# Where a last MLP stands beside the first non-local exponentials, and what waits ahead of it

### What does this kernel compute?

```python
t = layernorm(x.reshape(B, 32, 1024).transpose(0, 2, 1), pe_g, pe_b)
for i, shift in enumerate((0, 4)):            # two Swin blocks, windows of 8 x 8, 8 heads of 4 channels
    h = layernorm(t, n1g, n1b)                # rolled by -shift, cut into 16 windows of 64 tokens
    q, k, v = split_heads(h @ qw + qb)
    a = softmax(q @ k.T * SCALE + bias + mask)
    t = t + unwindow(a @ v @ pw + pb)
    t = t + gelu(layernorm(t, n2g, n2b) @ f1w + f1b) @ f2w + f2b
x = t.transpose(0, 2, 1).reshape(B, 32, 32, 32)
# non-local block, over all 1024 tokens of an image
xf = x.reshape(B, 32, 1024)
g = einsum('bcn,oc->bno', xf, Wg) + bg
f = softmax(einsum('bnc,bcm->bnm', xf.T, xf))
y = einsum('bnm,bmo->bno', f, g)
out = einsum('oi,bihw->bohw', Wz, y.T) + bz + x
```

### What was edited?

In the last attention unit the row maxima of the non-local block leave the places between the closing score products, and stand behind the sums. The non-local exponentials start at step 20 in place of 16, two to a step, until they are 13 steps behind the row maxima. The last MLP takes its products at steps 9, 11, 15 and 19 (before: 11, 13, 16 and 21), and each step from 9 to 19 gets one more product of constants, 128x128, into an unused bank (`keep_clock`). In the units with `k == 0` the sums are issued in two halves around the variances, and ScalarE takes the logarithm ahead of its copy of the sums. With `k == 1` VectorE normalises before the row maxima. With `k == 3` the fourth score product of the next unit stands ahead of the sums, and ScalarE copies the values between exponentials 2 and 3. GpSimd sets the constant rows of three images in the prologue, and of one in unit 10 (before: four in unit 10). In the prologue the second embedding's product comes earlier, and five products of constants are added.

```diff
         def aligned(h):
-            return ps[:, 2 + h, :]
+            return ps[:, 2, :]
...
-            def sums(u):
+            def sums(u, images=range(IMGS)):
...
-                for i in range(IMGS):
+                for i in images:
...
                     max_scores(u + 1, 2)
+                    max_scores(u + 1, 3)
                     sums(u)
                     queries_keys(u + 2, False)
-                    max_scores(u + 1, 3)
...
                         centred(pe, 2 + 2 * blk, pair, (xa, xb)[blk])
-                    sums(u)
-                    if k == 0:
+                        sums(u, range(0, 2))
                         variances(pe, 2 + 2 * blk, pair)
-                    elif k == 1:
+                        sums(u, range(2, IMGS))
+                    else:
+                        sums(u)
+                    if k == 1:
...
                 for i in range(IMGS):
                     if i == 2 and k == 2:
                         inverse_sums()
+                    if i == 2 and k == 3:
+                        values(u + 1, True)
                     exps(u, i)
-                if k == 3:
-                    values(u + 1, True)
...
                     squares(act, n, pair)
+                    logs(act, n, pair)
                     sums_copy(u)
-                    logs(act, n, pair)
...
                 else:
                     spread(u + 1)
+                if k == 1:
+                    normalised(dve, 2 + 2 * blk, pair, (xa, xb)[blk], hn)
...
-                        if k == 1:
-                            normalised(dve, 2 + 2 * blk, pair, (xa, xb)[blk], hn)
                     maxima(u + 1, at)
...
-        LEAD = 16
+        FIRST, LAG = 20, 13
...
-        AHEAD = 10
-        CENTRE_AT, VARY_AT, EXPAND_AT, CONTRACT_AT = 11, 13, 16, 21
-        NORM_AT, MLP_AT = 15, 22
-        THIRD_BANK_AT = 26
+        AHEAD = 9
+        CENTRE_AT, VARY_AT, EXPAND_AT, CONTRACT_AT = 9, 11, 15, 19
+        NORM_AT, MLP_AT = 14, 20
+        THIRD_BANK_AT = 24
+
+        def started(step):
+            return min(max(2 * (step - FIRST), 0), max(step - LAG, 0))
+
+        def due(step):
+            return range(started(step), started(step + 1))
...
                     if step < SCORES:
                         max_scores(step)
-                    if 0 <= e < SCORES:
-                        exp_scores(e)
...
+                    if step < FIRST:
+                        keep_clock(5, 1)
+                    for e in due(step):
+                        if e < SCORES:
+                            exp_scores(e)
...
             for blk in range(2):
                 gains(pool, blk)
-            bias_by_query(pool)
-            pool.wait_ge(s_rest, 16)
-            weights_pool(pool, 0)
...
+            pool.wait_ge(s_gain, 2)
+            zero_rows(range(0, 2))
+            pool.wait_ge(n_zero, 4)
+            bias_by_query(pool)
+            pool.wait_ge(s_byr, 1)
+            zero_rows(range(2, 3))
+            pool.wait_ge(s_rest, 16)
+            pool.wait_ge(n_zero, 6)
+            weights_pool(pool, 0)
...
             fold_tensor(1)
+            centred_aligned(pe, 1)
             pe.wait_ge(s_ln[0], 2)
             variances(pe, 0, 1)
+            keep_clock(0, 5)
             pe.wait_ge(s_fold, 2)
-            centred_aligned(pe, 1)
...
-                exp_scores(u, middle=lambda: ahead(0, 1), third=lambda: ahead(2, 3))
+                exp_scores(u)
                 project(u - 1)
-                ahead(4)
+                ahead(0, 1)
                 sums(u)
-                ahead(5, 6, 7, 8)
+                ahead(2, 3, 4, 5, 6)
+                project(u)
+                ahead(7)
                 nl_rows(0)
-                project(u)
-                ahead(9)
+                ahead(8)
...
             denominators(TOTAL - 2)
+            residual(dve, TOTAL - 2)
             for m in range(3):
                 maxima(m)
-            residual(dve, TOTAL - 2)
-            maxima(3)
-            maxima(4)
             denominators(TOTAL - 1)
-            for m in range(5, 9):
+            for m in range(3, 7):
                 maxima(m)
             residual(dve, TOTAL - 1)
-            maxima(9)
+            for m in range(7, AHEAD):
+                maxima(m)
```

More of the change, by code:

```diff
@@ L667, in exp_scores @@
                         third()
-            def sums(u):
+            def sums(u, images=range(IMGS)):
                 b = u % 2
[L671 to L674, removed]
-                for i in range(IMGS):
+                if images[0] == 0:
+                    pe.wait_ge(a_exp, 4 * u + 4)
+                    pe.wait_ge(a_vx, u + 1)
+                    after(pe, a_nd, u)
+                    after(pe, a_res, done["projected"])
+                for i in images:
                     for e in range(2):
@@ L680, in sums @@
                                                   ex[:, b, i, WTOK * h:WTOK * h + WTOK], start=(e == 0), stop=(e == 1))
-                mm.then_inc(a_pv, 1)
-                done["summed"] += 1
+                if images[-1] == IMGS - 1:
+                    mm.then_inc(a_pv, 1)
+                    done["summed"] += 1
             def project(u):
@@ L802, in exps, with values @@
                 nc.scalar.activation(ex[:, u % 2, i, :], ps[:, EXP_BANKS[i], :], ACT.Exp).then_inc(a_exp, 1)
-            def values(u, spread_ahead=False):
+            def values(u, keys_ahead=False):
                 b = u % 2
@@ L807, in values @@
                 after(act, a_pv, u - 1)
-                if spread_ahead:
-                    act.wait_ge(a_qx, u + 1)
+                if u == 0:
+                    act.wait_ge(a_qx, 1)
+                elif keys_ahead:
+                    act.wait_ge(a_kbd, keys_shared(u))
                 for w in range(2):
@@ L929, in spread @@
                 dve.wait_ge(a_k32, u + 1)
-                after(dve, a_vx, u)
+                after(dve, a_vx, u + 1 if u > 0 and keys_by_vector(u) else u)
                 after(dve, a_s, 4 * u - 4)
@@ L1236, in build @@
         SUMS_LAG, COPY_AT, FINISH_AT = 3, 11, 14
-        STEPS = SCORES + LEAD + FINISH_AT + 4
-        AHEAD = 10
-        CENTRE_AT, VARY_AT, EXPAND_AT, CONTRACT_AT = 11, 13, 16, 21
-        NORM_AT, MLP_AT = 15, 22
-        THIRD_BANK_AT = 26
+        STEPS = SCORES + LAG + FINISH_AT + 4
+        AHEAD = 9
[6 more added lines that the diff above has]
+            return range(started(step), started(step + 1))
         py = ps[:, 7, :]
@@ L1278, in max_scores @@
                     pe.wait_ge(a_red, 4 * TOTAL)
+                if m == 2:
+                    pe.wait_ge(a_exp, 4 * TOTAL)
                 if m == THIRD_BANK_AT:
@@ L1294, in values @@
                 pe.wait_ge(n_cr, 2 * i + 1)
+                after(pe, n_nd, 2 * i - 1)
                 if i == 0:
@@ L1326, in finish @@
                 pe.wait_ge(n_y, u + 1)
-                if u % 2 == 0:
-                    pe.wait_ge(n_gv, min(u // 2 + 2, IMGS))
+                pe.wait_ge(n_gv, u // 2 + 1)
                 pe.wait_ge(n_cr, min(u + 3, PARTS))
@@ L1339, in rest @@
                 for step in range(AHEAD, STEPS):
-                    e = step - LEAD
                     if step == CENTRE_AT:
@@ L1352, in rest @@
                         max_scores(step)
-                    if 0 <= e < SCORES:
-                        exp_scores(e)
-                    if (q := one_of(e - SUMS_LAG - QUEUED + 1, QUEUED, 2 * PARTS)) is not None:
-                        sums(q // 2, q % 2)
+                    if step < FIRST:
[3 more added lines that the diff above has]
+                            exp_scores(e)
+                        if (q := one_of(e - SUMS_LAG - QUEUED + 1, QUEUED, 2 * PARTS)) is not None:
+                            sums(q // 2, q % 2)
+                        if (u := one_of(e - FINISH_AT, BLOCKS, PARTS)) is not None:
+                            finish(u)
                     if (u := one_of(step - ROWS_AT, BLOCKS, PARTS)) is not None and u > 0:
@@ L1360, in rest @@
                         values(i)
-                    if (u := one_of(e - FINISH_AT, BLOCKS, PARTS)) is not None:
-                        finish(u)
             return max_scores, max_rows, rest
@@ L1423, in rest @@
                         maxima(step)
-                    for part in range(2):
-                        if (u := one_of(step - LEAD - FINISH_AT - 1 - 2 * part, BLOCKS, PARTS - 1)) is not None:
-                            invert_sums(u, part)
+                    for e in due(step):
+                        for part in range(2):
+                            if (u := one_of(e - FINISH_AT - 1 - 2 * part, BLOCKS, PARTS - 1)) is not None:
+                                invert_sums(u, part)
                 finish_last(PARTS - 1)
@@ L1449, in copy_result @@
                 nc.scalar.activation(nd2[:, u % 2, :], ps[:, 0, 0:2 * P], ACT.Copy).then_inc(n_nd, 1)
+            squares_last(act)
             shift_rows(0)
```

(13 more changed lines are left out.)

### What did one profiled run look like?

The page is one execution under the profiler, slowest core; times in us unless marked ns, Lnnn a source line. Parts: engine busy times, 40 slices in busy tenths (PEclk is TensorE's granted clock), DMA queues, the critical chain, the costliest instruction groups (busy, mean ns, idle before and its releaser), DMA issues. The chain is left out here.

```text
span 254.3 us, 8072 instructions; the slowest of 8 cores (245.2 to 254.3 us)
## 1 busy us (share of the span) xinstructions
PE 214.9 (85%) x3202; PEld 117.2 (46%) x3202; DVE 162.0 (64%) x332; ACT 169.8 (67%) x417; POOL 119.4 (47%) x169
## 2 busy tenths in 40 slices
PE   1779999998899777899678769967989999999981
PEld 1356465665634434635335342544433655555320
DVE  3147889989748678638478284738356778787212
ACT  2374588988986777986657686423167677777960
POOL 4314388878468557449738250833100931011120
PEclk9985599999999999999999897979559999999998
DMA  6536200000005111000021000350300442000000
GB/s 149 145 85 166 59 4 4 4 3 3 4 3 142 25 44 45 4 3 3 0 45 42 5 4 0 83 147 22 85 0 0 125 125 80 28 11 15 11 13 21
DMA packets 7809, 11.14 MB, mean 44 GB/s; under 512 B 1468, under 2 KB 3676, under 8 KB 7772
## 3 DMA queue, kind: packets, MB, share of 16 engines
q1 hardware_dynamic: 6524, 8.26, 13.1%
q0 software_dynamic: 768, 1.57, 2.4%
q10 hardware_dynamic: 480, 0.79, 1.1%
HBM read 3.26 MB, written 1.05 MB: 17 GB/s over the span
## 5 line engine op out<-in xcount | busy, mean ns | idle before, releaser
L1024 POOL TENSOR_TENSOR kbx<-k,cst 64x1024 fp32r<-64x1024 f32 (+1 forms) x32 | 57.8, 1810 | 27.0 <-ACT k L787 22.9
L1384 DVE TENSOR_REDUCE m<-ps 128x1 f32<-128x512 f32 x64 | 41.0, 678 | 21.4 <-PE ps L1267 21.3
L946 DVE TENSOR_REDUCE mneg<-ps 128x8 f32<-128x512 f32 x64 | 41.5, 686 | 18.4 <-PE ps L635 17.9
L1267 PE MATMUL ps<-rop,lop 127*128 127x512 f32 (+1 forms) x128 | 43.2, 457 | 4.7 <-DMA rop<-lo 2.2
L802 ACT ACTIVATE ex<-ps 128x512 f32<-128x512 f32 x64 | 33.4, 599 | 10.2 <-PE ps L665 10.2
L1466 ACT ACTIVATE ex<-ps 128x512 f32<-128x512 f32 x64 | 34.5, 604 | 5.9 <-PE ps L1267 5.9
L1267 PEld LDWEIGHTS ps<-rop,lop 127*128 127x128 f32 (+1 forms) x128 | 23.5, 203 | 23.1 <-DVE m L1384 7.9
L635 PE MATMUL ps<-kbx,qm 128*128 128x512 f32 x64 | 25.8, 466 | 3.5 <-ACT qm L796 1.3
L1036 POOL TENSOR_TENSOR ots<-nd,rden 128x256 f32<-128x256 f32 x16 | 11.7, 729 | 30.3 <-ACT rden L832 28.7
L933 DVE SCALAR_TENSOR_TENSOR qx<-ps,folds,cst 128x512 f32<-128x512 f32 x32 | 22.4, 741 | 0.0
L665 PE MATMUL ps<-bst,keyhot 128*128 128x512 f32 x64 | 22.1, 460 | 0.0
(11 more groups left out here) (130 smaller groups left out, 324.2 us busy)
## 6 DMA issues: line engine op xcount, KB each, us to landing
kbx<-byr SPq DMA_DIRECT2D x4, 256.0 KB, 3.6
kbx<-bmq SPq DMA_DIRECT2D x4, 256.0 KB, 3.2
kbx<-bmq SPq DMA_DIRECT2D x8, 128.0 KB, 3.3
rop<-hi SPq DMA_DIRECT2D x16, 64.0 KB, 2.4
lop<-hi POOLq DMA_DIRECT2D x16, 64.0 KB, 2.2
xa<-x_dram ACTq DMA_DIRECT2D x4, 128.0 KB, 6.5
byk<-biases_dram SPq DMA_DIRECT2D x4, 128.0 KB, 5.8
rop<-lo SPq DMA_DIRECT2D x8, 64.0 KB, 2.3
```

The source lines that it names most:

```text
L946: nc.vector.tensor_reduce(mneg[:, u % 2, NH * t:NH * t + NH], ps[:, 2 + at % 2, :].rearrange("p (h m) -> p h m", h=NH), AX_X, ALU.max, neg ...
L1024: nc.gpsimd.tensor_tensor(pairs(kbx, b, a)[r, ws], k32[r, b, ws].unsqueeze(2).broadcast_to([64, count, NH, WTOK]), head8[r].unsqueeze(1).u ...
L1267: return nc.tensor.matmul(out, lhs[:, i, nb * P:(nb + 1) * P], rhs[:, i, h * HALF:(h + 1) * HALF], start=True, stop=True)
L1384: nc.vector.tensor_reduce(m16[:, i % 2, nb, half:half + 1], max_bank(m), AX_X, ALU.max).then_inc(n_red, 1)
```

### What were the times without the change?

| | before |
|---|---|
| median of 3 runs | 254.36 us (253.93 to 255.93) |
| the profiled execution, its own time | 256.18 us |
| its span, slowest core (core 1) | 254.3 us |
| spans of the 8 cores | 245.2 to 254.3 us |
| granted TensorE clock, mean of core 1 | 0.924 |
| busy in the span: TensorE / VectorE / ScalarE / GpSimd | 214.9 / 162.0 / 169.8 / 119.4 us |
| TensorE busy in 200 to 230 us | 30.0 of 30.0 us |
| TensorE busy in 165 to 180 us | 11.1 of 15.0 us |

### Did it help?

New time over old: 0.9924, so faster.

| | before | after |
|---|---|---|
| median, 20 runs of each, taken in turn | 255.76 us | 253.53 us |
| ratio after / before | | 0.9924 (95% interval 0.9897 to 0.995) |
| the profiled execution, its own time | 256.18 us | 251.93 us |
| spans of the 8 cores | 245.2 to 254.3 us | 247.9 to 250.1 us |
| granted clock, mean of the slowest core | 0.924 | 0.967 |

A forecast was written before the change was run, and what follows sets the result against it. TensorE was taken to limit the non-local stretch, a chain of waits the joint before it. About 4.5 us there plus 1 to 3 us in attention made 6.5 us, so 248.0 us, range 243.5 to 253.0.

The forecast's parts named there:

- 4.5 us in the joint and behind it: Last attention unit to the end: first non-local exponential 6.5 us earlier, less 3.1 us for catching up, plus perhaps 1 us.
- 2 us in the attention part: Attention units: normalisation moved into VectorE's idle time, earlier variances and shorter late memsets were to bring 1 to 3 us.
- 3.4 us forecast for the joint: Between last attention unit and non-local stage: first exponential 6.5 us earlier, at about 185 us, less 3.1 us of TensorE catch-up.
- The last unit's closing products start 3.2 us earlier, and that passes on: Issued ahead of two waiting row maxima, they gain about 3.2 us, passing through sums and projection to the centring, about 174.5 us.
- The MLP chain of 13.8 us gets down to 10 or 11: From centring to first non-local exponential: fillers and fixed steps shorten 13.8 us, much of it at clock 0.50, to 10-11 us.
- Six exponentials in arrears cost 3.1 us: Non-local stage: before had about six exponentials more behind it at the same row maximum; they cost 3.1 us of TensorE.
- Three exponentials fewer alone at the end give 1 us: Kernel's end: three fewer exponentials stand alone there, which gives back perhaps 1 us.
- The attention part brings 1 to 3 us through the normalisation, the variances and the memsets: Attention units: the 2.37 us normalisation moves into VectorE's idle time; with earlier variances and shorter late memsets, 1 to 3 us.
- The way to the other side: Joint: fillers fail, chain stays 13.8 us or longer, catch-up stretches; all gain lost, about 258 us; slower by over 1%: 0.08.

### Why was the prediction wrong?

248.0 us was forecast, a gain of 6.5 us: 4.5 us in the joint and behind it, 2 us in the attention part. The direction was right, the measured gain was 0.8%. The main cause of the small outcome: the change removes 5.4 us ahead of unit 14, above all a fall of the clock, and gives 3.7 us back in the non-local stage, because its exponentials stand only 13 steps behind the row maxima. With the distance put back to 16, together with two waits at which no idle time of TensorE in the row maxima 32 to 63 had ended, the kernel took 247.73 us, ratio 0.9721 in place of 0.9924.

From unit 14 to the end the medians of the stages add up to 94.1 us before, 97.8 us after, and 94.3 us after with the distance at 16. So two steps failed by a like amount. The 3.4 us forecast for the joint (6.5 less 3.1) brought nothing even with the distance of before. And the short distance, which stood in the sum only as a gain of 1 us, cost 3.5 us net.

**The last unit's closing products start 3.2 us earlier, and that passes on: right at its place, wrong behind it.** They start 0.66 us behind the products ahead of them, before 3.97 us. From the first exponential of unit 14 to the last of unit 15 every core needs 9.8 us, before 14.8 us. But the row maxima behind it pace the stage, and they start when the transfer of the low halves lands, with either order: VectorE takes the first one 11.1 us behind the start of unit 14 before, 10.8 us after, and 10.7 us with the old order in the changed kernel. To the end of maximum 31 it is 48.4 us from unit 14 in the changed kernel and 46.3 us in the one before; with distance 16 it is 46.5 us. So the joint as a whole brought nothing over before. With the old order in the changed kernel it was 49.9 us: the new order is worth 1.5 us at these steps.

**The MLP chain of 13.8 us gets down to 10 or 11: wrong.** It took 16.26 us on the slowest core, as its products now wait for their steps and the first exponential for step 20. The 13.8 us were also those of a slow core: from the last MLP's squares to the first exponential the kernel before took 11.9 us there and 8.7 us in the median, the changed kernel 14.2 us in the median. The fillers didn't hold the clock either: it was 0.71 in the mean from 170 to 180 us on that core, and every core had a fall to 0.5 somewhere between 160 and 176 us. That length, however, isn't what sets the end: with the old steps and distance 16 squares to first exponential took 9.2 us, with the new ones 14.3 us, and the spans are 245.2 and 244.4 us in the median.

**Six exponentials in arrears cost 3.1 us:** no such price shows at the end. With the distance of 16, the first exponential at step 20 and two to a step, it is 46.5 us from unit 14 to row maximum 31; with the first at step 16 and none to catch up it is 46.4 us. The account was kept from a point that doesn't set the end.

**Three exponentials fewer alone at the end give 1 us: right, 1.3 us (19.3 to 18.0 us).** What the sum left out, at nothing and without a reason, is the price of that. Ahead of a part's first exponential a row of maxima has to be transposed (step 10), copied and sent. At 0.9 us to a step, a distance of 13 leaves three steps or 2.7 us, a distance of 16 six steps or 5.4 us. The fifth part's transfer alone took 3.35 to 4.58 us from its issue to its landing in the 8 cores. It follows four loads of tokens and a store; the other rows landed in 1.6 to 1.7 us. With the distance of 16, where the loads go out longer ahead of it, it took 2.5 to 3.5 us, and nothing waited. Row maxima 32 to 63 took 31.4 us in place of 28.5 us, in every core 30.7 us or more. The code shows this neighbourhood before any run: 13 - 10 steps against what the row's path needs; only the tail's gain was counted.

```profile
212.13 2.35 PE L1281 MATMUL ps<-rop,lop 128*128 128x512 f32 x5 [1.83 <-DMA rop<-cr]
```

That is TensorE's timeline on core 1 of the changed kernel: idle for 1.83 us in a stretch that had been without a gap. The window around it, 210 to 215 us, and that of core 2 with the distance of 16 (columns: window and length, busy time of TensorE, its weight loads, VectorE, ScalarE, GpSimd, then granted clock, DMA share, GB/s):

```profile
210.00:215.00 5.00, 3.17 (x10) 1.53 (x13) 2.43 (x5) 2.07 (x4) 0.46 (x2) 0.73 0.08 22
```

```profile
210.00:215.00 5.00, 5.00 (x37) 2.16 (x39) 5.00 (x10) 4.25 (x9) 1.07 (x3) 1.00 0.03 6
```

On cores 1 and 7 the clock fell behind that idle time (0.73 in this window), and they took 33.5 and 33.2 us for the stage. TensorE's direct wait for that row is 0.6 to 1.8 us in a core. That isn't all: the cores that waited least, 0.6 us, still took 2.2 us more for the stage than with the distance of 16. Rows that landed in 1.7 us held up TensorE's weight load too, by 0.35 to 0.38 us. How the rest divides between the refilling behind these waits, the clock and other neighbours at the short distance wasn't tried. With the row's transposition and copy one step earlier the stage took 31.2 us in the median, and 29.4 us in the one core where no product waited for the row; with its transfer from ScalarE's queue it took 33.3 us.

**The attention part brings 1 to 3 us through the normalisation, the variances and the memsets: too small, and the wrong term in front.** It brought 5.4 us: 1.1 us to unit 12, which no run takes apart, and 4.3 us from unit 12 to 14. The normalisation alone put back left 18.3 us there (changed kernel 18.8, before 23.1). The sums in one piece again, with ScalarE's logarithm behind its copy, took 21.0 us and brought the low clock back in five cores. Ahead of such a fall stands idle time of TensorE within the variances and for the logarithm, in the kernel before on core 1:

```profile
140.92 0.37 PE L317 MATMUL ps<-sq,cst 32*32 32x128 f32 x2 [1.48 <-issue]
142.07 1.12 PE L647 MATMUL ps<-qx,k 32*64 32x512 f32 x16 [0.78 <-ACT lnv L388]
```

The changed kernel still has up to 1.5 us of idle time near this place, but not the second wait behind it, and keeps its clock. So these two edits are worth 2.2 us of the 4.3 us. The rest no run shows by itself: in the kernel before, four of the five cores had a second fall between 153 and 159 us, which no core has in the changed kernel or with the sums alone put back. Both put back at once wasn't tried.

In the kernel before, the window from 139 to 158 us (same columns), first of core 0, then of core 1:

```profile
139.00:158.00 19.00, 16.74 (x298) 8.69 (x297) 12.63 (x27) 15.39 (x38) 10.43 (x10) 1.00 0.07 16
```

```profile
139.00:158.00 19.00, 14.42 (x206) 6.99 (x204) 10.19 (x18) 13.06 (x30) 6.82 (x5) 0.82 0.05 11
```

Core 0 kept the full clock and took 18.4 us from unit 12 to 14, core 1 had 0.82 and took 23.0 us. The profile of the slowest core showed a fall that three of eight cores didn't have; a comparison of the cores would have shown the largest term. The 2.37 us of the normalisation, which the prediction took for its length, was 0.69 us after the change. Before, GpSimd worked on `kbx` beside it, and it didn't after:

```profile
148.81 4.22 POOL L1024 TENSOR_TENSOR kbx<-k,cst 64x1024 fp32r<-64x1024 f32 x2 [3.24 <-ACT k L787]
148.89 2.37 DVE L402 TENSOR_TENSOR hn<-xb,rs 128x512 f32<-128x512 f32 x1
```

The Trainium skill says in "GPSIMD Engine Reference", "1. Specifications", that GpSimd shares its SBUF interfaces with VectorE and contends with VectorE instructions with two SBUF inputs. This normalisation has two, and the pair 2.37 and 0.69 us agrees. But company alone isn't enough: in the three cores of the kernel before that kept their clock it took 0.68 us, as in core 0, where `kbx` began 0.09 us behind it:

```profile
145.54 0.68 DVE L402 TENSOR_TENSOR hn<-xb,rs 128x512 f32<-128x512 f32 x1
```

So the long one came together with the fall of the clock: the five cores that had it took 2.32 to 2.38 us, and there `kbx` was under way first.

**The way to the other side** named in the prediction, fillers that don't hold the clock and a chain that stays as long, came true in its condition, and the price did not: with the distance at 16 the longer MLP chain cost nothing at the end (94.3 us from unit 14, before 94.1 us). The loss came from the steps behind it.

### What carries over to other kernels?

When a pipeline is drawn closer together, count at its new distance what has to travel in between (here a transposition, a copy and a transfer of over 3 us), before counting what the shorter tail gives back; the same change with a distance of 16 was another 2.0% faster, and 3.5 us of that stand in the stages that the distance touches. A gain at one engine's wait reaches the end only if the wait that paces the next stage moves too: here that was a transfer, and 4.7 us at the exponentials became 1.5 us at row maximum 31. In a program on several cores look at the cores apart before costing a stage: the slowest core's profile can show a fall of the clock that others don't have, and removing the idle time ahead of it can be the largest term.

### What did the runs show of the hardware?

- A fall of the clock comes and goes between cores of one execution with the same program: from unit 12 to 14, 18.1 to 19.2 us in three cores of the kernel before and 23.0 to 25.0 us in five. Idle times alike had unlike outcomes: with the sums in one piece, core 6 idled 1.87 + 0.82 us at the variances and kept its clock, core 2 idled 1.57 + 0.82 us and lost it.
- A row of 2 KB landed 1.6 to 1.7 us after its issue for seven of the eight rows of the changed kernel, and 3.35 to 4.58 us after it for the one right behind four loads of 64 KB and a store; from another engine's queue at the same place it took 3.40 to 4.67 us.
- A VectorE operation with two inputs in SBUF (128x512) took 2.32 to 2.38 us in the five cores where a GpSimd operation was under way when it started, and 0.68 us in the three where the GpSimd operation began just behind it.
- TensorE sat idle within the variances, 1.5 to 2.1 us in the cores that lost their clock in the kernel before, put down to "issue", that is with no wait that the profile shows. What it is, wasn't tried.
